# A residual formed in the depthwise stage, and a pixel convolution whose copies sit on other engines

**Profiler page.** The page is one execution under the profiler, slowest core; times in us unless marked ns, Lnnn a source line. Parts: engine busy times, 40 slices in busy tenths (PEclk is TensorE's granted clock), DMA queues, the critical chain, the costliest instruction groups (busy, mean ns, idle before and its releaser), DMA issues.

```text
span 1852.2 us, 38214 instructions
## 1 busy us (share of the span) xinstructions
PE 1445.7 (78%) x10164; PEld 1151.7 (62%) x10165; DVE 1131.4 (61%) x2469; ACT 782.2 (42%) x1988; POOL 599.9 (32%) x500
## 2 busy tenths in 40 slices
PE   0493988968999999999998505999999999962222
PEld 0493888854667666666666404888888888851111
DVE  6895334324678878877886535666666666644333
ACT  0592444433456556655664322333333333322221
POOL 0000111112215655555554521444444444440000
PEclk9996878877889799988996557999999999985555
DMA  8425435456647676757662372222322223227776
GB/s 293 110 72 177 160 148 194 175 162 144 144 108 181 157 173 147 178 149 173 153 165 60 98 219 72 86 89 90 90 88 84 89 90 90 79 70 174 171 169 146
DMA packets 327462, 250.74 MB, mean 135 GB/s; under 512 B 219529, under 2 KB 305118, under 8 KB 326708
## 3 DMA queue, kind: packets, MB, share of 16 engines
q1 hardware_dynamic: 306687, 207.59, 42.2%
q0 software_dynamic: 20736, 42.69, 6.9%
HBM read 152.07 MB, written 105.57 MB: 139 GB/s over the span
## 4 chain that ended last, share of the span: by engine, by line
PE 57%; DVE 16%; DMA 11%; issue 6%; ACT 5%; SPq 3%; DVEq 1%; POOL 1%; ACTq 0%; POOLq 0%
PE ps L715 13%; PE ps L700 12%; DMA aux<-y_d 6%; PE ps L535 4%; PE ps L553 4%; PE ps L501 4%; ACT pool_ L1289 2%; PE ps L684 2%; PE ps L563 2%; PE ps L608 2%; PE ps L580 2%; DMA pool_<-in_ffn_w 2%; PE ps L572 2%; PE ps L604 2%; DVE big L815 2%
## 5 line engine op out<-in xcount | busy, mean ns | idle before, releaser
L1543 POOL DMA_INDIRECT y_d<-pool_,to_s x176 | 252.3, 1433 | 325.1 <-DVE pool_ L1189 287.1
L1518 POOL DMA_INDIRECT rows_d<-aux,idx_s x192 | 201.0, 1047 | 178.2 <-DVE idx_s L1052 115.5
L715 PE MATMUL ps<-pool_,aux 128*128 x2112 | 247.0, 273 | 6.2 <-DVE aux L1181 3.2
L700 PE MATMUL ps<-aux,pool_ 128*128 128x256 f16 x2112 | 246.7, 274 | 1.0 <-ACT aux L1450 0.6
L715 PEld LDWEIGHTS ps<-pool_,aux 128*128 128x128 f16 x2112 | 199.0, 98 | 49.2 <-issue 25.5
L700 PEld LDWEIGHTS ps<-aux,pool_ 128*128 x2112 | 205.9, 98 | 26.9 <-issue 2.3
L1450 ACT ACTIVATE aux<-ps,b_s 128x256 f32<-128x256 f32 x352 | 137.9, 474 | 161.9 <-DVE aux L1181 161.6
L743 PE MATMUL ps<-ident_s,aux 108*128 108x108 f32 x192 | 42.9, 396 | 148.2 <-DVE aux L1222 148.2
L1189 DVE SCALAR_TENSOR_TENSOR pool_<-ps,pool_ 128x512 f32<-128x512 f32 x88 | 60.9, 691 | 141.2 <-PE ps L715 141.2
L1496 POOL COPY aux<-big 128x324 f32 x64 | 29.2, 457 | 360.6 <-PE ps L501 185.1
L553 PE MATMUL ps<-pool_,se_w_s 81*81 81x512 f32 x256 | 136.8, 660 | 4.5 <-DMA pool_<-k_d 4.5
(11 more groups left out here) (205 smaller groups left out, 3105.2 us busy)
## 6 DMA issues: line engine op xcount, KB each, us to landing
pool_<-rows_d SPq DMA_DIRECT2D x88, 258.0 KB
aux<-y_d SPq DMA_DIRECT2D x32, 648.0 KB
big<-in_x SPq DMA_DIRECT2D x2, 5184.0 KB, 20.9
xn_d<-big SPq DMA_DIRECT2D x16, 648.0 KB, 3.0
v_d<-aux SPq DMA_DIRECT2D x64, 162.0 KB, 1.9
ks_d<-aux SPq DMA_DIRECT2D x64, 162.0 KB, 2.0
pool_<-xn_d SPq DMA_DIRECT2D x32, 324.0 KB
pool_<-k_d SPq DMA_DIRECT2D x32, 324.0 KB
```

What stands on the lines that cost most here:

```text
L700: last = nc.tensor.matmul(o, w_s[:, a, bass.ds(e * (4 * PIECE) + (k * HID + j * 128), 128)], xh_s[:, par, b, k * SLOTS:(k + 1) * SLOTS], s ...
L715: last = nc.tensor.matmul(ps[:, 6 + par, s * C:(s + 1) * C], hh_s[:, par, a, j, s * 128:(s + 1) * 128], w_s[:, b, bass.ds(e * (4 * PIECE) ...
L1518: nc.gpsimd.indirect_dma_start(out=rows_d[:, :], out_offset=bass.IndirectOffsetOnAxis(ap=idx_s[0:Q, slot, k:k + 1], axis=0), in_=xf_s[0:Q, ...
L1543: nc.gpsimd.indirect_dma_start(out=y_d[:, :], out_offset=bass.IndirectOffsetOnAxis(ap=to_s[:, par, k:k + 1], axis=0), in_=yo_s[:, par, k, ...
```

**Timings so far.**

| what | value |
|---|---|
| median of 3 runs | 1861.31 us (1850.16 to 1864.3) |
| profiled execution, its span | 1854.0 us, 1852.2 us |
| pixel stage, about 69 to 150 us | PE busy 80.23, DVE 74.96, ACT 76.84 of 81 us |
| depthwise stage, about 208 to 400 us | PE 164.67, DVE 73.84, ACT 86.00 of 192 us; clock 0.81 |
| attention, 600 to 1020 us | PE 406.90, DVE 327.49, ACT 243.14, POOL 225.08 of 420 us; clock 0.88; DMA share 0.61 |
| store of 648 KB (xn_d), issue to landing | 3.0 us, median |
| attention turns | L636 first at 542.16 us, twelve turns later at 978.31 us (36.3 us each); the shortest is 34.3 us |

**Reference program.**

```python
xn = _ln_c(x)
k1 = conv1d_over_channels(xn, se_key_w, taps=9) + se_key_b      # per pixel
out1 = sum_d(window_over_channels(v)[d] * softmax(a)[d]) + k1   # v = depthwise 3x3 of xn
k1s = relu(bn(depthwise3x3(xn)))
out2 = k1s + softmax(a2) * xn                                   # softmax over the pixels
x = x + alpha * out1 + (1 - alpha) * out2
t = tokens(x);  t = t + moe(_ln_t(t))
```

**Modification.** In the pixel stage the copy of the normalised pixels back to `big` moves from VectorE to GpSimd, the eviction of the transposed pixels from ScalarE to VectorE, and the transposes use TensorE's transpose instead of a product with the identity. In the depthwise stage x and the half of k1 that was overwritten are loaded again, VectorE forms x + alpha k1 + (1 - alpha) k1s with two operations a quad, and the sum is stored to `r_d`. Attention loads `r_d` in place of x and k1, GpSimd's `residual` goes, and VectorE has one addition less. `places` moves to the next turn, behind the band product, and GpSimd issues the scatter in threes, each after the ones before have landed.

```diff
+            def load_inputs(i, par):
+                sp.dma_start(res_s[:, par]..., x[:, bass.ds(i * part, part)]).then_inc(S[f"xr_in{par}"], 16)
+            for i in range(2):
+                load_inputs(i, i)
...
+            def load_low(q, slot):
+                sp.dma_start(low_s[:, slot], k1_d[:, bass.ds(q * (QUAD * HW), QUAD * HW)]).then_inc(S[f"low_in{slot}"], 16)
+            def store_rest(i, par):
+                sp.wait_ge(S["rq_c"], (i + 1) * DEPTH + 2 * CREDIT)
+                sp.dma_start(r_d[:, bass.ds(i * part, part)], res_s[:, par]...).then_inc(S[f"st_r{par}"], 16)
+            def sp_part(i, par, come, first=False, low=0, ahead=True):
+                ...   (the stores of xn and k1, as before)
                 for k in range(DEPTH):
                     q = i * DEPTH + k
                     for dst, src, made in ((v_d, v_s, "v_c"), (ks_d, ks_s, "ks_c")):
                         sp.wait_ge(S[made], q + 1 + CREDIT)
                         sp.dma_start(...).then_inc(S[f"st_v{k}"], 16)
+                    if k < low:
+                        sp.wait_ge(S["mk_c"], q + CREDIT)
+                        load_low(q + DEPTH - 1, (k + DEPTH - 1) % DEPTH)
+                    if k == 1 and not first:
+                        store_rest(i - 1, 1 - par)
+                    if k == DEPTH - 1 and not first and ahead:
+                        sp.wait_ge(S[f"st_r{1 - par}"], 16 * come + CREDIT)
+                        load_inputs(i + 1, 1 - par)
...
-                for dst, src, come in ((kc_s, ks_d, "c_in"), (xc_s, xn_d, "c_in"), (kr_s, k1_d, "rk_in"),
-                                       (xr_s, x, "rk_in")):
+                for dst, src, come in ((kc_s, ks_d, "c_in"), (xc_s, xn_d, "c_in"), (rc_s, r_d, "rk_in")):
...
-                        last = nc.tensor.matmul(ps[...], xp_s[...], ident_s[:, :], start=True, stop=True)
+                        last = nc.tensor.transpose(ps[...], xp_s[...], ident_s[:, :])
...
+                if not h and valid(2 * i - 8):
+                    places(i - 4, min(2 * i - 4, GROUPS) if isinstance(i, int) else 2 * i - 4)
...
-                if h and valid(2 * i - 6):
-                    places(i - 3, 2 * i - 2)
...
             (VectorE, pixel stage: xn_back out, transposed in)
-            xn_back(0, 0)
-            xn_back(1, 1)
-            with dve.Fori(0, PIX_TURNS // 2 - 1) as i:
+            transposed(0, 0)
+            with dve.Fori(0, PIX_TURNS // 2) as i:
                 for par in range(2):
+                    transposed(i * 2 + par + 1, 1 - par)
                     k1_out(i * 2 + par, par)
-                    xn_back(i * 2 + par + 2, par)
...
             (VectorE, depthwise stage, in each quad behind the copy to pt_s)
+            def with_keys(q, par, slot, come, low, lows):
+                dve.wait_ge(S[f"xr_in{par}"], 16 * come)
+                if low:
+                    dve.wait_ge(S[f"low_in{slot}"], 16 * lows)
+                    k1 = low_s[:, slot]
+                else:
+                    k1 = pool_[:, bass.ds(q * (QUAD * HW), QUAD * HW)]
+                nc.vector.scalar_tensor_tensor(res_s[:, par, slot], k1, alpha_s[:, 0:1], res_s[:, par, slot],
+                                               ALU.mult, ALU.add).then_inc(S["mk_c"], 1)
+            def with_spatial(q, par, slot):
+                dve.wait_ge(S["ks_c"], q + 1 + CREDIT)
+                nc.vector.scalar_tensor_tensor(res_s[:, par, slot], ks_s[:, slot]..., alpha_s[:, 1:2],
+                                               res_s[:, par, slot], ALU.mult, ALU.add).then_inc(S["rq_c"], 1)
...
                     nc.vector.tensor_copy(pt_s[...], ps[0:HW, 4 + par, :]).then_inc(S["pt_c"], 1)
+                    with_keys(q, k // DEPTH, k % DEPTH, i + 1, low, i * 2 + (k // DEPTH + 1))
+                    if k >= 2 or not first:
+                        with_spatial(q - 2, (k - 2) % (2 * DEPTH) // DEPTH, (k - 2) % DEPTH)
...
             (VectorE, attention, without_band)
-                link(nc.vector.tensor_tensor(e3, e3, kc_s[...], ALU.add))
-                dve.wait_ge(S["r1_c"], g + 1)
-                nc.vector.scalar_tensor_tensor(x1_rows(g), e_s[...], alpha_s[:, 1:2], kr_s[...], ALU.mult, ALU.add)
+                nc.vector.tensor_tensor(x1_rows(g), e_s[...], rc_s[...], ALU.add).then_inc(S["t_c"], 1)
...
+            def xn_back(i, par):                        # GpSimd
+                pool.wait_ge(S["xp_c"], i + 1)
+                nc.gpsimd.tensor_copy(by_pixel(big)[:, bass.ds(i * PIX, PIX), :], xp_s[:, par]).then_inc(S["xb_c"], 1)
...
-            def residual(g, par, i):                    # GpSimd
-                nc.gpsimd.tensor_scalar(kr_s[:, par], kr_s[:, par], alpha_s[:, 0:1], None, ALU.mult)
-                nc.gpsimd.tensor_tensor(kr_s[:, par], kr_s[:, par], xr_s[:, par], ALU.add).then_inc(S["r1_c"], 1)
```

More of the change, by code:

```diff
@@ L25 @@
 CHUNK = 32
-AUX = 4640
+AUX = 8528
+AUX_SHARED = 4640
 TAP_ROWS = 64 + 11
@@ L33 @@
 EARLY = 8
-PER_TURN = 43
+PER_TURN = 41
 REGION = BS * HW + SLOTS
@@ L46 @@
 CREDITED = """k1_c k1_ev tr_c xt_c xb_c v_c ks_c pt_c e_c x1_c fin_c gel_c cv_p mb_p tq_p st_v0 st_v1
-              st_v2 st_v3 lg_p raw_p msk_c t_c band_p w2_p xft_c lgr_c sent0 sent1 yo_c
-              back_p tag_c idx2_c""".split()
+              st_v2 st_v3 lg_p raw_p msk_c t_c band_p w2_p xft_c lgr_c yo_c
+              back_p tag_c idx2_c mk_c rq_c rq_c st_r0 st_r1""".split()
 def metaformer_kernel(nc, x, taps, tap_bn, tap_rows, toeplitz_mask, ident, band_masks, rot_masks, zstrings,
@@ L74, in dram @@
             return nc.dram_tensor(name, shape, fp32, kind="Internal").ap()
-        xn_d, k1_d, v_d, ks_d = (dram(n, [BS, C * HW]) for n in ("xn_d", "k1_d", "v_d", "ks_d"))
+        xn_d, k1_d, v_d, ks_d, r_d = (dram(n, [BS, C * HW]) for n in ("xn_d", "k1_d", "v_d", "ks_d", "r_d"))
         rows_d = dram("rows_d", [EXPERTS * REGION + SLOTS, WIDE])
@@ L136, in take_aux @@
             aux_at[0] += words
-            assert aux_at[0] <= AUX
+            assert aux_at[0] <= (AUX if aux_at[0] - words >= AUX_SHARED else AUX_SHARED)
             a = a if dt == fp32 else a.bitcast(dt)
@@ L172, in metaformer_kernel @@
         ks_s = take_aux(128, DEPTH, QUAD, HW)
+        aux_at[0] = AUX_SHARED
+        res_s = take_aux(128, 2, DEPTH, QUAD * HW)
+        low_s = take_aux(128, DEPTH, QUAD * HW)
         cursor[0] = 0
         kq_s = take(HW, 2, 2, G, C)
-        xc_s, vc_s, kc_s, xr_s, kr_s = (take(128, 2, HALVES, G, HW) for _ in range(5))
+        xc_s, vc_s, kc_s, rc_s = (take(128, 2, HALVES, G, HW) for _ in range(4))
         a_s = take(HW + 1, 2, G, C)
@@ L188, in metaformer_kernel @@
         sm_s = take(128, 2, 4, HALVES * G)
+        cursor[0] += 2 * HALVES * TOK
         attention_end = cursor[0]
@@ L252, in metaformer_kernel @@
                    k1_out0 k1_outm k1_out1 u_in0 u_in1 xp_c xb_c tr_c xt_c k1_c k1_ev tab_in mask_in tab_c xq_c rk_in0
-                   rk_in1 mb_p mb_e0 mb_e1 tq_p pt_c cv_p v_c ks_c r1_c st_v0 st_v1 st_v2 st_v3 ch_d ch_g kq_in0
+                   rk_in1 mb_p mb_e0 mb_e1 tq_p pt_c cv_p v_c ks_c st_v0 st_v1 st_v2 st_v3 ch_d kq_in0
                    kq_in1 c_in0 c_in1 v_in0 v_in1 t_c se1_p a_c lg_p lgs_c ex_c ar_c arx_c raw_p msk_c sa1_p a2_c
                    l2_p l2m_c e_c band_p x1_c phase_a wst_in0 wst_in1 wst_in2 whi_c wlo_c b2_in rm_p rw_c mean_c
-                   t1_p lgr_c sq_c ln_c rstd_c nmr_c probs_c ex2_c tot_c tri_p xft_c idx_c sent0 sent1
+                   t1_p lgr_c sq_c ln_c rstd_c nmr_c probs_c ex2_c tot_c tri_p xft_c idx_c
                    scat0 scat1 ends_c base_c pad_out tab_r rin0 rin1 tt_p xhi_c xlo_c h_p gel_c hhi_c
                    hlo_c w2_p yo_c tag_c idx2_c yst0 yst1 gat0 gat1 mx0_c mix_c back_p fin_c out_s meta_c settle_s xk_c
-                   settle_a""".split()
+                   settle_a
+                   xr_in0 xr_in1 low_in0 low_in1 low_in2 low_in3 mk_c rq_c st_r0 st_r1""".split()
         S = {n: sem(n) for n in names}
@@ L300, in _ @@
             sp.wait_ge(S["win_out"], 16)
+            part = DEPTH * QUAD * HW
+            def load_inputs(i, par):
+                sp.dma_start(res_s[:, par].rearrange("b k n -> b (k n)"),
+                             x[:, bass.ds(i * part, part)]).then_inc(S[f"xr_in{par}"], 16)
+            for i in range(2):
+                load_inputs(i, i)
             def load_bands(i, par):
@@ L319, in _ @@
             sp.wait_ge(S["xb_c"], PIX_TURNS + CREDIT)
[L320 to L325, removed]
+            def load_low(q, slot):
+                sp.dma_start(low_s[:, slot], k1_d[:, bass.ds(q * (QUAD * HW), QUAD * HW)]).then_inc(S[f"low_in{slot}"], 16)
+            sp.wait_ge(S["k1_outm"], 16)
+            for q in range(DEPTH - 1):
+                load_low(q, q)
+            def store_rest(i, par):
+                sp.wait_ge(S["rq_c"], (i + 1) * DEPTH + 2 * CREDIT)
+                sp.dma_start(r_d[:, bass.ds(i * part, part)],
```

(142 more changed lines are left out.)

**Outcome.** Change in run time: +3.9%.

The changed kernel took 1928.45 us (median of 10 runs, 1924.1 to 1943.4) beside 1858.8 us of the kernel before on the same chip: a ratio of 1.0387, 95% interval 1.0358 to 1.0416. The forecast was 1857 us, with a range up to 1893.

The account below looks back on a forecast made before the run. It took ScalarE, VectorE and TensorE to bound the pixel stage together, TensorE the depthwise stage and most of attention. Sum: 1861 − 11 (pixel) + 37 (depthwise) − 30 (attention), about 1857 us, range 1818 to 1893.

Parts of the forecast that it names:

- the depthwise stage: Depthwise stage, bound by TensorE: late x loads, seven times 5 us, and 2 us for the last store, +37 us.
- attention: Attention stage: 2 us a turn back, and the start, where loads are awaited, −30 us in all.
- the pixel stage: Pixel stage: a turn of three pixels falls from 2.95 to 2.55 us; 27 turns give back about 11 us.
- VectorE's two operations: Depthwise stage: two more VectorE operations a quad, about 0.5 us each, fit barely beside its 0.69 us copy.
- The late x load: Depthwise stage: x, issued behind the part's last quad, makes TensorE's operand some 4 us late in each chunk but the first.
- the last store: Depthwise stage: 2 us added to the sum for the last store.
- the 3.0 us: Depthwise stage: time taken for a transfer of the size of the x load.
- The clock's share: Depthwise stage: TensorE's clock sinks when it idles and may take 2 us more with each late x load.
- the later running-count product: Attention: TensorE's wait for this product was to shrink; with fewer VectorE operations, GpSimd arithmetic and loads, 2 us a turn.

**Why the prediction was wrong.**

Two terms of the sum failed: the depthwise stage was put at +37 us and lost 83, and attention was put at -30 us and lost 15. The number for the pixel stage came as forecast.

The main cause of the loss is that VectorE, which copies TensorE's next operand, waits in its order for arrays that the change loads again in the depthwise stage, x above all. With neither x nor the lower half of k1 loaded, but every operation and the store of the sum kept, that stage took 236.3 us instead of 314.7 us (231.7 us before the change), and the kernel 0.9756 of the time before (in a variant that also issues the scatter's twelve transfers in a row). So 78 of the 83 us lost there hang on the loads. With x alone not loaded it took 253.8 us, 61 us less than in the changed kernel. With all the loads kept, but x issued three quads ahead in pieces of one quad, it took 276.0 us, so 39 us hang on when and in what pieces x is loaded and not on its bytes.

- **Pixel stage, right number, two errors.** 11 us were forecast from a turn of 2.55 us, and the first matrices are ready 12 us sooner. But ScalarE's normalisation alone sets 2.3 us a turn now, which over 27 turns is some 17 us against the 2.95 us of before. The two loads of x that the change issues at the start of this stage took part of that back: without them the matrices came another 3 to 4 us sooner (at 162.9 and 163.9 us instead of 167.1).
- **VectorE's two operations, right.** They were said to fit barely between the copies. They take 0.54 to 0.55 us each, and the variant without the loads was only 236.3 - 231.7 = 4.6 us slower in the stage.
- **The late x load, right mechanism, wrong size.** The forecast said: x is issued only behind the part's last quad, so in each chunk but the first TensorE gets an operand 4 us late, and its clock may cost 2 us more. The sum took seven times 5 for this (4 and 2 would be 6) and 2 for the last store. The load came just there, but x cost 61 us, 8.7 us for each of the seven chunks. In one of them VectorE went on only 6.7 us after the load's issue, not 3.0; TensorE waited 6.8 us a time (40.9 us over 6) and up to 8.3, not 4. The failing step is the 3.0 us: it was the time of a store of that size where nothing was loaded again, and it was used for a load that stands between 486 KB issued just before and 972 KB just behind it. Which of these delayed it was not tested. The clock's share was too small as well: in the whole stage the same 1663 products took TensorE 226.7 us instead of 193.6, 33 us more, where 2 us a chunk would be 14.
- **The reload of k1, missing.** The forecast gave it no time. Even with x issued three quads ahead, VectorE waited 23.1 us for k1 in 200 us of trace and the stage took 276.0 us; taking out both loads gave 236.3. With x left out, the four chunks that load k1 again took 30.8 to 32.3 us and the others 26.8 to 29.2, so k1 cost some 3 us a chunk there, about 13 us in all (an estimate from these chunks). How the 40 us between 276.0 and 236.3 divide among late issue, traffic and smaller pieces was not separated.
- **Attention, a gain that is not explained and a cost at nothing.** 30 us were forecast from an operation less on VectorE, no GpSimd arithmetic, fewer loads and the later running-count product. With the scatter's twelve transfers in a row the stage took 607.4, 617.9 and 607.9 us in three variants against 633.7, a gain of 16 to 26 us. Which of the reasons gave it was not tested, and there is one that the forecast did not name: before, ScalarE waited 30.9 us in all for a flag that GpSimd raises in its own order after a scatter; the change also lets ScalarE wait for the scatter itself, and without the threes that wait is 2.7 us. In the changed kernel the stage took 648.8 us: the scatter goes out in threes, each after the ones before have landed, so one pair's twelve issues take 22 to 28 us, where they take 16 in a row. ScalarE then waits for the slot (50.0 us in all), TensorE waits for ScalarE (18.7 us, with the twelve in a row 5.7), and the granted clock from 560 to 1060 us is 0.87 (with the twelve in a row 0.91). This edit was in the diff and got no term in the sum; with it taken back alone the kernel took 1.0244 of the time before instead of 1.0387.
- **The two losses together.** With x ahead and the scatter in a row the kernel took 1.0003 of the time before; either alone left it at 1.0239 and 1.0244. Within the intervals the two gains add up.

On the clock: in the depthwise stage the mean granted clock was 0.71 after and 0.80 both before and with no loads, the two levels being 1.2 and 2.4 GHz, and it fell behind TensorE's waits: behind one of 8.35 us it was 0.50 from 306 to 312 us, where it had been 0.83 from 285 to 298 us. The Trainium skill, "TensorE: Matmul & The Clock Gate", section "HAM oscillation — how this bites in real kernels", describes the same pattern: a wait for a transfer between bursts of products lets the clock drop, and each burst starts cold. The trace agrees, with products of 2.53 us behind the wait and 1.28 us ahead of it.

**What to carry to other kernels.**

A load that feeds an in-order engine is priced from the moment its buffer comes free to the engine's next operation for the bottleneck, and with the queue as full as it will be, not as it was. Work that fits in an engine's idle time can still cost a stage, through the operands it waits for: here the two operations stood behind the copy of their own quad, and their wait for x still held up the copy of the next. So load their inputs well ahead, and check that the lead is enough: three quads were for x, but not for k1. Each wait added inside an "off the path" sequence is counted with the buffer that the sequence holds; here one edit alone ate a gain of 16 to 26 us and 15 us more.

**What was not expected of the hardware.**

GpSimd's strided copy of 128x768 elements took 1.56 us, about VectorE's 1.52 us for the same copy. TensorE's transpose needs one instruction where the product with the identity needed two: six in 0.82 us against twelve in 1.60 us a turn. Waiting for three scattered transfers to land cost 3.5 us beyond their issue on average (163.9 us over 47 waits) and up to 5.3, so twelve transfers in four groups took 22 to 28 us to issue, and 16 us in a row.
